# Issuing every engine's instructions into one block of code in place of many

### Which function is being tuned?

```python
logp = log_softmax(xn, axis=-1);  p = exp(logp)
kl   = sum(p * logp, -1)[:, None] - einsum('id,jd->ij', p, logp)
attn = softmax(-kl, axis=-1)
out  = x + einsum('ij,jd->id', attn, x_normalised)
out += (silu(xn @ wg.T) * (xn @ wu.T)) @ wd.T      # int32 weights / 127, hidden size 3072
```

### What does the change do?

The object that opened a block of code for each decorated function is replaced with one that calls the function at once with the engine. The instructions, their order on each engine and their semaphores stay; all of an engine's instructions now follow each other in the one block that is open.

```diff
-        block = ctx.enter_context(nc.Block())
+        class _B:
+            def tensor(self,f): f(nc.tensor)
+            def vector(self,f): f(nc.vector)
+            def scalar(self,f): f(nc.scalar)
+            def gpsimd(self,f): f(nc.gpsimd)
+            def sync(self,f): f(nc.sync)
+        block = _B()
```

### What did one profiled run look like?

One profiled execution on the slowest core, in us unless ns is written; L12 is line 12 of the kernel. 1 busy time (PEld: TensorE's weight loads), 2 busy tenths in 40 slices (PEclk: granted clock), 3 DMA queues, 4 the chain that ended last, 5 costly groups with the idle time before them and its releaser, 6 DMA issues.

```text
span 861.8 us, 9336 instructions; the slowest of 8 cores (857.1 to 861.8 us)
## 1 busy us (share of the span) xinstructions
PE 752.3 (87%) x3768; PEld 355.5 (41%) x3840; DVE 259.2 (30%) x292; ACT 220.3 (26%) x269; POOL 12.7 (1%) x25
## 2 busy tenths in 40 slices
PE   0023679999999999999999999999999999999997
PEld 0023434444444444444444444444444444444443
DVE  4447420100201102112721272137113712361136
ACT  1788663042150240122012201220121022102210
POOL 5000000000000000000000000000000000000000
PEclk9996689999999999999999999999999999999999
DMA  8999999994000013550320032013201320000027
GB/s 231 232 105 114 106 114 103 113 106 50 1 0 2 0 23 76 98 98 14 85 50 0 21 78 50 0 31 68 49 1 37 62 49 1 0 2 0 1 98 293
DMA packets 82889, 55.17 MB, mean 64 GB/s; under 512 B 78160, under 2 KB 78160, under 8 KB 82272
## 3 DMA queue, kind: packets, MB, share of 16 engines
q0 software_dynamic: 2976, 27.30, 23.2%
q1 hardware_dynamic: 79872, 27.28, 13.6%
HBM read 46.17 MB, written 27.26 MB: 85 GB/s over the span
## 4 chain that ended last, share of the span: by engine, by line
PE 85%; ACT 7%; issue 3%; DMA 2%; DVE 2%; POOL 0%; ACTq 0%; DVEq 0%; POOLq 0%
PE ps L186 12%; PE ps L641 10%; PE ps L629 10%; PE ps L701 10%; PE ps L626 9%; PE ps L638 9%; PE ps L698 9%; PE ps L469 7%; PE ps L471 7%; DMA x_sb<-x 2%; PE ps_bf L359 1%; ACT ps L259 1%; ACT xnT L300 1%; ACT L238 1%; ACT scr L655 1%
## 5 line engine op out<-in xcount | busy, mean ns | idle before, releaser
L701 PE MATMUL ps<-arena 128*128 128x512 bf16 x384 | 145.5, 379 | 2.7 <-ACT scr L655 1.9
L641 PE MATMUL ps<-xnT,arena 128*128 128x512 bf16 x384 | 145.5, 379 | 0.8
L629 PE MATMUL ps<-xnT,arena 128*128 128x512 bf16 x384 | 145.5, 379 | 0.8
L698 PE MATMUL ps<-arena 128*128 128x512 bf16 x368 | 139.4, 379 | 7.1 <-DVE arena L669 4.1
L669 DVE TENSOR_TENSOR arena<-scr,ps 128x1024 bf16<-128x1024 f32 x48 | 58.6, 1221 | 281.8 <-ACT scr L655 281.8
L626 PE MATMUL ps<-xnT,arena 128*128 128x512 bf16 x369 | 139.8, 379 | 1.8 <-DVE x_sb L484 1.8
L638 PE MATMUL ps<-xnT,arena 128*128 128x512 bf16 x369 | 139.9, 379 | 0.0
L710 DVE SCALAR_TENSOR_TENSOR x_sb<-ps,x_sb 128x1024 f32<-128x1024 f32 x96 | 117.6, 1225 | 51.0 <-PE ps L701 50.9
L186 PE MATMUL ps<-arena,xnT 128*128 128x512 bf16 x501 | 114.0, 387 | 5.4 <-ACT arena L206 4.7
L655 ACT ACT_TABLE_LOAD x24 | 30.8, 1283 | 319.6 <-PE ps L641 319.6
L471 PE MATMUL ps<-arena 128*128 128x512 bf16 x255 | 96.1, 377 | 2.4 <-DVE arena L560 1.4
(11 more groups left out here) (55 smaller groups left out, 413.7 us busy)
## 6 DMA issues: line engine op xcount, KB each, us to landing
x_sb<-x POOLq DMA_DIRECT2D x8, 1024.0 KB, 18.0
o<-x_sb SPq DMA_DIRECT2D x16, 512.0 KB, 2.7
wg_bf<-wg POOLq DMA_DIRECT2D x4, 1536.0 KB, 82.8
wu_bf<-wu POOLq DMA_DIRECT2D x4, 1536.0 KB, 96.4
wd_bf<-wd POOLq DMA_DIRECT2D x4, 1536.0 KB, 173.2
arena<-wg_bf SPq DMA_TRANSPOSE x48, 2.9
arena<-wu_bf SPq DMA_TRANSPOSE x48, 2.9
arena<-wd_bf SPq DMA_TRANSPOSE x24, 4.2
```

The costliest lines, as they stand in the source:

```text
L629: te.matmul(base[:, 512:1024], lg, xnT_sl(dc, th * 1024 + 512, 512), start=st_, stop=sp_)
L641: ins = te.matmul(base[:, 1536:2048], lu, xnT_sl(dc, th * 1024 + 512, 512), start=st_, stop=sp_)
L698: te.matmul(ps03[:, q5 * 1024: q5 * 1024 + 512], lh, wdT_sl(b2, hcb * 1024, 512), start=st_, stop=sp_)
L701: ins = te.matmul(ps03[:, q5 * 1024 + 512: q5 * 1024 + 1024], lh, wdT_sl(b2, hcb * 1024 + 512, 512), start=st_, stop=sp_)
```

### How fast was the old version?

| what | before |
|---|---|
| time, median of 3 runs | 862.36 us (861.18 to 1011.58) |
| the profiled execution: own time, span of the slowest core | 863.36 us, 861.8 us |
| TensorE matmul busy | 752.3 us (87%) |
| VectorE / ScalarE busy | 259.2 us (30%) / 220.3 us (26%) |
| ScalarE table loads L655 (Silu), idle before them | 24 of 1283 ns, 319.6 us waiting for TensorE's L641 |
| ScalarE table loads L206 (score Exp), idle before them | 16 of 1283 ns, 130.1 us, 128.0 waiting for L186 |
| ScalarE table loads L238, L402, L300, L259, L500 | 8, 6, 3, 1, 1, each 1283 ns |
| TensorE busy from 45.8 to 116.4 us; from 116.4 to 348.0 us | 30.95 of 70.6 us; 224.09 of 231.6 us |
| VectorE busy from 45.8 to 116.4 us | 37.35 of 70.6 us |
| VectorE's wait for TensorE's transposes at L348 | 4.7 us in 6 waits |

### Faster or slower?

The kernel now needs 2.6% less time.

| what | before | after |
|---|---|---|
| time, median of 10 runs | 861.49 us | 839.66 us |
| ratio of times, 95% interval | | 0.9743 (0.9732 to 0.9753) |
| spans of the eight cores | 857.1 to 861.8 us | 836.4 to 838.4 us |
| ScalarE table loads | 59 | 2 |
| ScalarE busy, slowest core | 220.3 us | 146.2 us |

One of the ten executions before (1011.58 us) and three after (894.14 to 962.40 us) fell into a slower state, in which the cores of one die run longer at a lower clock, and every ratio here leaves such executions out.

What follows compares the result with a forecast made beforehand. The prediction took ScalarE and its loop over TensorE's transposes to bound the prologue, and TensorE from 116 us on. Terms of 14.2, 3.8, 2, 1 and 1.5 made 22.5 us, giving 840 us, range 832 to 851 us.

Steps and rivals of the forecast that it cites:

- Almost all loads go: ScalarE, whole kernel: with one block a table load remains only where the function leaves the loaded set; 59 loads before.
- The rival: ScalarE's prologue: a load at every change of function keeps most loads; gain 5 us, near 857 us; within 2% had chance 0.22.
- The 40 loads of the score Exp and of Silu: Loads of L206 and L655, while ScalarE waits for TensorE anyway: given nothing, except the first of L206.
- The prologue's loads: ScalarE's prologue: L238, L402 and L300 loads 14.2 us, three more on the chain 3.8, those passed beside it 2.
- Gaps between blocks: Between the blocks of code: removing these gaps gives about 1 us.
- TensorE's wait of 4.66 us ahead of the second part of the first scores: TensorE before L186: the wait of 4.66 us should almost close.
- the clock: TensorE behind the wait before L186: if its clock stays up, up to 3 us more, of which 1.5 counted.
- The way to a slower kernel: Fetching the straight code of the single block: stalls would be needed, no row shows a sign; slower by over 2% 0.03.

### Why was the prediction right?

The main cause, shown: ScalarE lost 57 of its 59 activation-table loads, and 19 of these lay in the stretch up to the first score Exp, where ScalarE and the loop from its Exp over TensorE's transposes and VectorE's copies set the pace. In the kernel before, each block of ScalarE's code has a load of its own; in one block there are two, one ahead of the first Ln, whose set serves Ln, Exp, Square and Copy up to 334 us, and one for Silu. With the many blocks kept and only those two loads written by hand the kernel took 839.68 us, the same as with one block (839.66). With one block and all 59 loads put back by hand it took 860.39 us, against 861.49 before. Without the repeated loads, the blocks and the jumps between them cost nothing that shows: 0.0 us, known to about 1.5 us.

The Trainium skill, in "ScalarE activation tables: per-element evaluation and per-set limits", section "Table sets in the compiler and the runtime", says that loads are placed per block; the counts here agree, 59 against 2.

Point by point:

- Almost all loads go, as several functions share a set: right, 2 are left. The rival, a load at every change between Ln, Exp, Square and Copy (857 us), did not come: none stands between the Square at 24.42 us and the Exp at 94.86 us.
- The 40 loads of the score Exp and of Silu are worth nothing, except the first: right. With one block and only the other 39 in place, beside the first of all (38 more than in the kernel after, 48.8 us of ScalarE) the kernel took 839.00 us. ScalarE waits for TensorE there, so a load moves into the wait.
- The prologue's loads give 20.0 us (14.2 by the shares of the chain of waits, 3.8 for three loads more that lie on it, 2 for those that it passes beside): right in size. Four cores (1, 2, 5, 6) ran the second part of the first scores at full clock before as after, so that the clock of that part does not enter: their median from x's arrival to the first M2 was 116.00 us before, and on all cores after it is 96.17 us, 19.8 us less. No run prices the three parts of the sum singly, so that they add up to within 0.2 us is partly luck. The 19 loads last 19 x 1.283 = 24.4 us, so some 4.5 us were taken up. One load, at 17.73 us, cost nothing (1.3 us), since ScalarE still waits 5.08 us for x's DMA behind it. Most of the rest was taken up in the loop: in the kernel after, ScalarE's Exp there waits for VectorE's copies (L354) 8.5 us in four waits, 2.0 to 2.2 us each, where before it had waited 6.1 us in three for TensorE's transposes. A plain step of two tiles went from 7.33 us (80.81 to 88.15) to 6.22 us (62.81 to 69.03), 1.1 us for its one load; the step with two Ln pairs went from 9.26 us (64.22 to 73.48) to 6.96 us (55.85 to 62.81), 2.3 us for three loads (3.85). VectorE is now what bounds those steps: it is busy 17.06 of the 19.1 us from 62.8 to 81.9 us. The load that each step of the kernel before began with, and the one at 17.73 us:

```profile
17.73 1.28 ACT L238 ACT_TABLE_LOAD   x1 [2.42 <-DVE st_mv L229]
...
64.22 1.28 ACT L402 ACT_TABLE_LOAD   x1 [2.03 <-PE ps_bf L359]
...
73.48 1.28 ACT L402 ACT_TABLE_LOAD   x1
...
88.15 1.28 ACT L402 ACT_TABLE_LOAD   x1 [2.03 <-PE ps_bf L359]
```

- Gaps between blocks give 1 us: not borne out. With many blocks and two loads the kernel took 839.68 us, with one block 839.66 us. With all 59 loads in place one block was 1.1 us below many blocks (860.39 against 861.49); whether that is gaps is open.
- TensorE's wait of 4.66 us ahead of the second part of the first scores nearly closes, and the clock gives 1.5 us of at most 3: right. The wait is 0.40 us. What the clock gave differs by core. In the kernel before, the four cores that waited 3.07 to 3.52 us took 7.07 us for that part's 32 matmuls, and 115.59 to 116.00 us to the first M2; the four that waited 4.33 to 4.66 us took 8.49 to 9.96 us, and 117.41 to 118.89 us. So a core that lost the clock lost 1.4 to 2.9 us, and the time goes by the slowest core. With three loads put back on the path that ends that wait, the kernel took 845.00 us, 5.3 more than after, 3.85 of it the loads' own, which leaves 1.5 us. Its slowest core waited 4.71 us and took 9.90 us, at a granted clock of 0.71 in the mean, part of it at 1.2 and part at 2.4 GHz. The second part on one of the four unslowed cores of the kernel before (core 1):

```profile
115.88 7.07 PE L186 MATMUL ps<-arena,xnT 128*128 128x512 bf16 x32 [3.30 <-ACT arena L206]
```

- The sum was 22.5 us for 840 us; measured 21.8 us for 839.66 us. Of that the loads are about 19.8 us (20.0 forecast), which leaves some 2.0 us for the clock (1.5 forecast). The 1 us for the gaps is the term that no run bears out, and it offsets what the clock gave beyond its term.

The way to a slower kernel, stalls in fetching straight code, did not show: the part of the span behind the first M2 takes 717.80 us after against 718.24 before (medians of eight cores). The Trainium skill, in "Runtime: NRT & Kernel Launch", section "Instruction fetch mechanics", says that a taken branch to code outside the fetched window stalls; by that rule the many blocks would have cost time of their own where a jump leaves that window, which no row here shows. With the many blocks and two loads the kernel took 839.68 us, so whatever the jumps here did, none of it shows.

### What carries over to other kernels?

Look in the profile for table loads that repeat on one line, count how many distinct sets the functions need, and price only the loads that something waits for: here 19 of 57 brought 20 us, and the rest nothing. The cure does not need one block: two loads written by hand brought the same with all blocks in place, as long as every function has its set loaded ahead of it. A load taken out of a loop can bring less than its own time, when another engine is close behind: here 1.1 of 1.28 us in a plain step, with VectorE next.

### What did the runs show of the hardware?

A reload of a set that is already loaded takes as long as a real change. With one block and all 59 loads written by hand, one load behind the first changes the set and 57 name the set that is there; their mean is 1283 ns, as for the two loads of the kernel after. The activation behind a load begins 10 to 20 ns after its end (first load at 13.31 for 1.28 us, Ln at 14.61; the change to Silu at 334.03, Silu at 335.32; with only the late loads put back, a reload at 99.57, Exp at 100.86). The Trainium skill, in "ScalarE: Activation LUTs", section "What ACT_TABLE_LOAD costs", gives 1283 ns for the load and agrees so far; its further 1380 ns of draining per switch shows in no row here. The one change of set comes after 38.47 us of waiting, so draining ahead of it could not have shown.

A wait of TensorE lowered its granted clock on some cores and not on others. With the three loads put back, seven cores waited 3.54 to 5.16 us ahead of the second part of the first scores and then took 8.71 to 10.02 us for it; one waited 3.31 us and took 7.07 us, at a granted clock of 1.00 (2.4 GHz). From x's arrival to the first M2 the eight took 100.28 to 103.23 us; in the kernel after, with hardly a wait there, 96.14 to 96.89 us. What decides whether a core loses the clock over such a wait is not shown.
